# Second attention: the next batch's queries and keys made one fifth earlier on TensorE

## The chip, the core and the metric

The kernel runs on one core of one Trainium2 chip. The core has TensorE (PE, matrix products into eight PSUM banks), VectorE (DVE), ScalarE (ACT), GpSimd (POOL) and SyncE (SP, which issues most DMAs). Each engine runs its own queue of instructions in order; semaphores are all that ties the queues together. The metric is the time of one execution on the device, in microseconds, as the median of several runs. A profile of one execution gives the start and duration of every instruction.

## What is computed

Sixteen sequences (batches) of 256 tokens with 128 channels pass two layers. Each layer adds to the tokens the product of a mixing part (attention) and a gate (a mixture of experts). The change lies in the attention of the second layer, 16 heads of 8 channels, causal:

```python
def _L1_attn_ref(x, w_qkv, w_proj):
    N_HEAD = 16
    B, T, C = x.shape
    D = C // N_HEAD
    q, k, v = jnp.split(x @ w_qkv, 3, axis=-1)
    ...
    att = jnp.einsum('bhqd,bhkd->bhqk', q, k) * scale
    att = jnp.where(causal[None, None], att, jnp.finfo(att.dtype).min)
    att = jax.nn.softmax(att, axis=-1)
    y = jnp.einsum('bhqk,bhkd->bhqd', att, v)
    return y.transpose(0, 2, 1, 3).reshape(B, T, C) @ w_proj
...
x = x + s * g              # end of layer 0: the joins
xn = _layernorm(x, axis=-1)
s = _L1_attn_ref(xn, ...)
g = _silu(_L1_ffn_ref(xn, ...))
x = x + s * g
```

## The kernel before

A function `walk` sets the order of the work. Every engine calls it with its own functions under the same names, so one list of steps gives the program order of each queue. After layer 0 the list has these stages: the **joins** (`join`, `norm` and `norm_end` for eight groups of tokens: layer 0's results are added up, normalised and turned, and the router's logits are made), the **routing** of layer 1 (`route`), the **second scatter** (`scatter(1, e, 18)`: GpSimd sends token rows to their experts by 64 indirect DMAs in 18 portions, while `mf` splits layer 1's weights into two halves), and layer 1's experts.

Attention of the second layer is spread beside these stages in *fifths*. Step t has five fifths: `mha1(t, 0)`, `mha1(t, 1)`, `mha1(t, 2)`, `mha2(t, 0)` and `mha2(t, 1)`. Steps overlap by one batch: step t makes the first scores of batch t (`s1_four`, L762 and L765), whose maxima VectorE takes (L1758), and the second, turned scores of batch t-1 (`s2_four`, L785 to L792), whose exponentials ScalarE takes (`exps`, L1232). Fifths 0 to 19 (steps 0 to 3) lie beside the joins, 20 to 37 (steps 4 to 6 and the first three fifths of step 7) beside the second scatter, the rest beside the experts.

TensorE's `mha2(t, 0)` makes the values of batch t (`values1`, L736), the first half of the queries and keys of batch t+1 (`queries_keys1(t + 1, 0)`, L727, two banks), turns the maxima (`maxima_turned`, L771), and weighs the values of batch t-1 (`weigh`, L804 and L806, two banks). `mha2(t, 1)` makes the second half of the queries and keys (two more banks), and turns the weighed values of batch t-1 (`outputs_turned`, L817). `weigh` waits for all exponentials of batch t-1, `outputs_turned` for both copies of the weighed values out of PSUM: ScalarE's `weighed_moved` (L1239) and VectorE's (L1766). The first scores of batch t+1 wait for all four splits of its queries and keys.

ScalarE in the same two fifths: it copies the values (L1213), the two banks of the first half (`heads_hi`, L1205), the turned maxima (L1219) and the first weighed bank (L1239); then the second half's two banks (L1205). Its copy goes to one of two buffers, and waits until VectorE has split what lay there. VectorE: it splits the first half (`heads_split`, L1746), copies the second weighed bank (L1766), splits the second half (L1746), and takes the heads out of the turned values (L1777, L1779).

PSUM's banks are given out in turn from a ring of eight (`Ring.take`): who takes a bank waits for the last reader of what was in it eight takes before. The order in which TensorE takes banks therefore also sets these waits.

In the joins TensorE makes the router's logits (L411) and turns the normalised rows (L428) behind fifths 1 and 4 of a step. ScalarE's queue has the norm's squares there (L900, which wait for VectorE's mean, L1342), the copy of the turned rows (L939) and the gate's silu. Behind the logits VectorE chooses the experts (from L1398 on) after steps 1 and 3; the routing starts from the last choice. In the second scatter a portion of GpSimd's DMAs (L1894) waits for a fifth two portions earlier: for the second scores in fifths 0 to 2, for `weigh` in fifth 3, for `outputs_turned` in fifth 4.

Of the kernel before, what the change touches and what calls it, by code (L numbers as in the profile page):

```python
# [13 lines left out]
NT, NB, NG = 32, 16, 8  # L14
# [3 lines left out]
INV2PI = 0.15915494309189535  # L18
MAGIC = 12582912.0
EXP_LN, EXP_TANH, TANH_SIN = "natural_log_exp_and_others", "exp_and_others", "silu_and_others"  # L20
OUTPUTS_EARLY = 7
TICKS = (7, 8, 9, 0, 10, 11, 0, 12, 13, 0, 14, 15, 0, 16, 0, 17, 18, 19, 0)
S1_ROUNDS = ((0, (0, 1, 2, 3)), (1, (0, 1)), (1, (2, 3)))
S2_ROUNDS = ((0, (0, 1)), (0, (2, 3)), (1, (0, 1, 2, 3)))
# [43 lines left out]
def build(nc, A, out):  # L68
    with ExitStack() as ctx:
# [317 lines left out]
        def _(eng):  # L387
# [3 lines left out]
            def bank(key, *until):  # L391

                b, before = rings[0].take(*until)
                for w in before:
                    eng.wait_ge(*w)
                bank_of[key] = b
                return b
# [142 lines left out]
            def outputs(b):  # L540

                v, S = bufV[b % 3], bufS
                A4 = bufAT[b % 2].rearrange("p (u h c) -> p u h c", u=2, h=4)
                q4 = bufQ[b % 3].rearrange("p (h c) -> p h c", h=4)
                if b > 0:
                    eng.wait_ge(*o_y.at(b - 1))
                eng.wait_ge(*att_masked.at(b))
                for c in range(2):
                    for u in range(2):
                        for h in range(4):  # L550
                            mm(o_banks[c][32 * h:32 * h + 32, 64 * u:64 * u + 64], v[64 * c:64 * c + 64, u, h, c, :], A4[64 * c:64 * c + 64, u, h, :],
                               start=(u == 0), stop=(u == 0 and c == 0))
                for n in range(1, 4):
                    u, c = n // 2, n % 2
                    eng.wait_ge(*state.at(b, 2 * (n - 1)))
                    for h in range(4):
                        o = 128 * (n - 1) + 32 * h
                        i = mm(o_banks[c][32 * h:32 * h + 32, 64 * u:64 * u + 64], S[:, o:o + 32], q4[:, h, 64 * n:64 * n + 64], start=False)
                    if n > 1:
                        i.then_inc(o_mm.sem, 1)  # L560
# [14 lines left out]
            def gla(t, part):  # L575
                def at(b):
                    return 0 <= b < NB
# [7 lines left out]
                elif part == 1:  # L585
                    if at(t - 3) and t >= OUTPUTS_EARLY:
                        outputs(t - 3)
# [8 lines left out]
                else:  # L596
                    if at(t - 3) and t < OUTPUTS_EARLY:
                        outputs(t - 3)
# [117 lines left out]
            def queries_keys1(b, half):  # L716

                for n in (2 * half, 2 * half + 1):
                    k = bank(("qk1", b, n), m_qk_moved.at(b, n))
                    if n == 0:  # L720
                        eng.wait_ge(*n_moved.at(8 + b // 2))
                        if b == 0:
                            eng.wait_ge(*ld["qk"].at(0))
                            eng.wait_ge(*set_dve.at(0))
                    for z in range(2):
                        c = 128 * (2 * n + z)
                        j = mm(k[:, 256 * z:256 * z + 256], Wqk[:, c:c + 128], xnT[:, 256 * b:256 * b + 256])  # L727
                    j.then_inc(m_qk.sem, 1)

            def values1(b):  # L730
                k = bank(("v1", b), m_v_moved.at(b))
                if b == 0:
                    eng.wait_ge(*ld["v"].at(0))
                    eng.wait_ge(*set_pool.at(0))
                for u in range(2):
                    i = mm(k[:, 128 * u:128 * u + 128], xnT[:, 256 * b + 128 * u:256 * b + 128 * u + 128], Wv)  # L736
                i.then_inc(m_v.sem, 1)
# [13 lines left out]
            def s1_four(b, n):  # L751

                u, gs = S1_ROUNDS[n]
                Q, K = QT[b % 2], KT[b % 2]
                w = 128 * (u + 1)
                four = four_banks(("s1", b, n), lambda i: m_max.at(b, 4 * n + i), 5 * b + n in behind_experts)
                if n == 0:
                    eng.wait_ge(*m_qk_moved.at(b))
                for m, g in enumerate(gs):
                    for i, k in four:  # L760
                        p = slice(32 * i, 32 * i + 32)
                        mm(k[:, w * m:w * m + w], Q[p, g, 128 * u:128 * u + 128], K[p, g, 0:w], start=(m == 0), stop=False)  # L762
                for i, k in four:
                    kv_ = k[:, :].rearrange("p (n c) -> p n c", c=w)
                    mm(kv_[:, :, w - 128:w], identb, bc(negb, 1, [128, len(gs), 128]), start=False).then_inc(m_s1.sem, 1)  # L765
# [8 lines left out]
            def s2_four(b, n):  # L774

                kt_, gs = S2_ROUNDS[n]
                Q, K = QT[b % 2], KT[b % 2]
                q0, w = 128 * kt_, 256 - 128 * kt_
                four = four_banks(("s2", b, n), lambda i: m_exp.at(b, 4 * n + i), 5 * (b + 1) + n in behind_experts)
                if n == 0:  # L780
                    eng.wait_ge(*m_neg_moved.at(b))
                for m, g in enumerate(gs):
                    for i, k in four:
                        p = slice(32 * i, 32 * i + 32)
                        mm(k[:, w * m:w * m + w], K[p, g, q0:q0 + 128], Q[p, g, q0:256], start=(m == 0), stop=False)  # L785
                for m, g in enumerate(gs):
                    for i, k in four:
                        p = slice(32 * i, 32 * i + 4)
                        mm(k[:, w * m:w * m + w], selb[p, g, :], negT[p, q0:256], start=False, stop=False)
                for i, k in four:  # L790
                    kv_ = k[:, :].rearrange("p (n c) -> p n c", c=w)
                    mm(kv_[:, :, 0:128], identb, bc(negtb, 1, [128, len(gs), 128]), start=False).then_inc(m_s2.sem, 1)  # L792
# [27 lines left out]
            def heads_out(b):  # L820
                k = bank(("yt", b), m_yt_moved.at(b))
                eng.wait_ge(*m_y.at(b))
                for u in range(2):
                    i = eng.transpose(k[:, 128 * u:128 * u + 128], yt[:, 128 * u:128 * u + 128], ident)
                i.then_inc(m_yt.sem, 1)

            def project1(b):
                k = bank(("proj", b), s1_done.at(b))
                eng.wait_ge(*m_yt_moved.at(b))
                for u in range(2):  # L830
                    i = mm(k[:, 128 * u:128 * u + 128], yT[:, 128 * u:128 * u + 128], Wproj)
                i.then_inc(m_proj.sem, 1)

            def mha1(t, n):
                if t == 0 and n == 0:
                    queries_keys1(0, 0)
                    queries_keys1(0, 1)
                if t < NB:
                    s1_four(t, n)
                if 0 <= t - 1 < NB:  # L840
                    s2_four(t - 1, n)
                if n == 0 and 0 <= t - 2 < NB:
                    heads_out(t - 2)
                if n == 1 and 0 <= t - 2 < NB:
                    project1(t - 2)

            def mha2(t, part):
                if part == 0:
                    if t < NB:
                        values1(t)  # L850
                    if t + 1 < NB:
                        queries_keys1(t + 1, 0)
                    if t < NB:
                        maxima_turned(t)
                    if 0 <= t - 1 < NB:
                        weigh(t - 1, 0)
                        weigh(t - 1, 1)
                    return
                if t + 1 < NB:
                    queries_keys1(t + 1, 1)  # L860
                if 0 <= t - 1 < NB:
                    outputs_turned(t - 1)
# [424 lines left out]
        def _(eng):  # L1287
# [293 lines left out]
            def gla(t, part):  # L1581
                def at(b):
                    return 0 <= b < NB
                if part == 0:
                    if at(t - 1) and t < OUTPUTS_EARLY:
                        decays(t - 1)
                    if at(t - 3):
                        states(t - 3)
                    if at(t - 4) and t >= OUTPUTS_EARLY:
                        gated(t - 4)  # L1590
                    if at(t - 1) and t >= OUTPUTS_EARLY:
                        decays(t - 1)
                elif part == 1:
                    if at(t - 2):
                        masked(t - 2)
                    if at(t + 1):
                        gate_low(t + 1)
                    if at(t - 4) and t < OUTPUTS_EARLY:
                        gated(t - 4)
# [554 lines left out]
```

## Time and profile before

| what | us |
|---|---|
| median of 3 runs | 1014.22 (1012.45 to 1017.33) |
| the profiled execution | 1011.67 |
| its span, first to last instruction | 1009.8 |
| first matmul of L727 | 429.4 |
| joins with attention, steps 0 to 3 | 429 to 526 |
| routing of layer 1 | 526 to 551 |
| second scatter with attention, steps 4 to 6 and part of 7 | 551 to 651 |

All times of rows are microseconds from the start of the span. The timeline gives an instruction's start, its duration, engine, line, operation, operands and how often it came in a row; in brackets stands how long the engine had been idle before it, and which instruction released it ("remote" where the trace names none). Matmuls overlap one another, and their ends are modelled. The chain of waits follows the work that ended last backwards, from each step to what released it; it counts time that is not overlapped, so a group of matmuls is a little shorter there than in the timeline.

### The profile page before, as it was taken

How to read it: one execution, taken by the hardware profiler on the slowest of the kernel's cores; microseconds unless marked ns; L12 is line 12 of the kernel's file. 1: busy time of each engine (PE TensorE's matmuls, PEld its weight loads, DVE VectorE, ACT ScalarE, POOL GpSimd, SP SyncE). 2: the span in 40 equal slices, each digit the busy share in tenths (PEclk: the TensorE clock that was granted, in tenths of full speed). 3: DMA queues.
4: the chain of work that ended last, by engine and by line, in shares of the span. 5: the costliest groups of instructions: out<-in, count | busy, mean ns of one | idle time of the engine just before them, and what ended most of it. 6: DMA issues, size and time to landing. Idle time of an engine off the chain costs nothing.

```text
span 1009.8 us, 22725 instructions
## 1 busy us (share of the span) xinstructions
PE 746.5 (74%) x8837; PEld 578.7 (57%) x8854; DVE 650.1 (64%) x1222; ACT 630.8 (62%) x1187; POOL 456.5 (45%) x479
## 2 busy tenths in 40 slices
PE   6756567999999996078772876587978978888750
PEld 4534345788888886055451544365656756766540
DVE  5656444776676753776677544575677777787647
ACT  5653344777687654557550444466777878878775
POOL 5275554034434546100003656423457566656642
PEclk8767777999999999587795777889999999999975
DMA  9711111101111111700000523301111111111063
GB/s 311 291 45 50 54 48 44 43 23 49 47 36 47 49 46 36 195 1 2 1 2 14 187 82 88 92 1 33 29 38 34 40 41 38 34 41 28 19 162 110
DMA packets 62364, 63.87 MB, mean 63 GB/s; under 512 B 7378, under 2 KB 52322, under 8 KB 62132
## 3 DMA queue, kind: packets, MB, share of 16 engines
q1 hardware_dynamic: 53300, 43.99, 15.0%
q0 software_dynamic: 8960, 18.43, 5.6%
q8 instruction: 73, 1.20, 0.5%
q14 instruction: 31, 0.25, 0.1%
HBM read 31.84 MB, written 30.55 MB: 62 GB/s over the span
## 4 chain that ended last, share of the span: by engine, by line
PE 40%; DVE 20%; ACT 18%; issue 12%; another core or an unknown queue 6%; POOL 1%; DMA 1%; SPq 0%; ACTq 0%; DVEq 0%
ACT arena L1232 4%; PE bank L727 4%; PE bank L681 3%; PE bank L792 3%; PE bank L804 3%; ACT L887 2%; DVE arena L1758 2%; DVE arena L1524 2%; PE bank L495 2%; PE bank L537 2%; PE bank L496 2%; PE bank L497 2%; DVE arena L1645 2%; DVE arena L1665 2%
## 5 line engine op out<-in xcount | busy, mean ns | idle before, releaser
L1913 POOL DMA_INDIRECT ys<-arena x152 | 170.1, 1119 | 182.0 <-ACT arena L1161 54.0
L1894 POOL DMA_INDIRECT xs<-arena x128 | 128.7, 1006 | 74.6 <-issue 32.8
L1232 ACT ACTIVATE arena<-bank 128x512 f32<-128x512 f32 x192 | 99.0, 601 | 85.4 <-PE bank L792 52.6
L1758 DVE TENSOR_REDUCE arena<-bank 128x2 bf16<-128x512 f32 (+1 forms) x192 | 119.0, 681 | 39.3 <-PE bank L765 30.9
L667 PE MATMUL bank<-arena 128*128 128x128 bf16 x608 | 106.9, 221 | 11.4 <-DVE arena L1610 4.2
L668 PE MATMUL bank<-arena 128*128 128x128 bf16 x608 | 106.8, 221 | 0.0
L669 PE MATMUL bank<-arena 128*128 128x128 bf16 x608 | 106.8, 220 | 0.0
L887 ACT ACT_TABLE_LOAD x72 | 92.4, 1283 | 1.3
L1746 DVE SCALAR_TENSOR_TENSOR arena<-arena,bank 128x512 bf16<-128x512 bf16 x64 | 45.9, 745 | 68.6 <-ACT arena L1205 61.4
L667 PEld LDWEIGHTS bank<-arena 128*128 x608 | 60.5, 99 | 16.1 <-issue 10.8
L727 PE MATMUL bank<-arena 128*128 128x256 f32 x256 | 65.3, 401 | 0.9 <-issue 0.9
L668 PEld LDWEIGHTS bank<-arena 128*128 x608 | 60.0, 99 | 0.3
L669 PEld LDWEIGHTS bank<-arena 128*128 x608 | 59.8, 98 | 0.0
L1849 POOL TENSOR_TENSOR arena<-arena 128x4 f32<-128x4 f32 x16 | 16.1, 1009 | 87.3 <-DVE arena L1335 80.8
L697 PE MATMUL bank<-arena 128*128 x320 | 43.9, 296 | 14.7 <-POOL arena L1959 12.1
L1959 POOL TENSOR_TENSOR arena<-arena 128x1024 f32<-128x1024 f32 x19 | 44.8, 2355 | 21.0 <-ACT arena L1142 19.1
L727 PEld LDWEIGHTS bank<-arena 128*128 128x128 f32 x256 | 49.0, 201 | 8.7 <-issue 2.6
L697 PEld LDWEIGHTS bank<-arena 128*128 128x128 f32 x320 | 41.6, 209 | 17.8 <-issue 17.2
L762 PE MATMUL bank<-arena 32*128 32x256 bf16 (+1 forms) x512 | 22.4, 270 | 37.3 <-DVE arena L1746 15.3
L495 PE MATMUL bank<-arena 128*128 128x256 bf16 x128 | 39.9, 311 | 11.0 <-issue 9.2
L1205 ACT ACTIVATE arena<-bank 128x512 bf16<-128x512 f32 x64 | 36.5, 608 | 15.6 <-PE bank L727 14.9
L1954 POOL TENSOR_TENSOR arena<-arena 128x512 f32<-128x512 f32 x40 | 40.6, 1033 | 11.2 <-DVE arena L1665 11.2
(235 smaller groups left out, 2039.0 us busy)
## 6 DMA issues: line engine op xcount, KB each, us to landing
xs<-arena SPq DMA_DIRECT2D x19, 516.0 KB, 7.8
arena<-xs SPq DMA_DIRECT2D x38, 258.0 KB
arena<-ys SPq DMA_DIRECT2D x32, 256.0 KB, 5.1
arena<-in_MF SPq DMA_DIRECT2D x8, 512.0 KB
ys<-arena POOLq DMA_INDIRECT x152
arena<-in_x SPq DMA_DIRECT2D x8, 256.0 KB, 5.6
arena<-in_W SPq DMA_DIRECT2D x8, 256.0 KB, 3.1
xs<-arena POOLq DMA_INDIRECT x128
```

The lines of the kernel that those rows point to most:

```text
L495: mm(o, Wqk0[:, 0, c], X[:, 0, :], stop=False)
L667: mm(o, hi, b[:, 0, c4], stop=False)
L668: mm(o, hi, b[:, 1, c4], start=False, stop=False)
L669: i = mm(o, lo, b[:, 0, c4], start=False)
L697: i = mm(k[:, 128 * j:128 * j + 128], tb[g % 2][:, h0:h0 + 128], D, start=(c == 0), stop=(c == 1))
L727: j = mm(k[:, 256 * z:256 * z + 256], Wqk[:, c:c + 128], xnT[:, 256 * b:256 * b + 256])
L887: eng.preload_act_table_set(name)
L1232: act(PT[kt_][:, i, gs[0]:gs[0] + len(gs), :], bank_of["s2", b, n, i][:, :].rearrange("p (g q) -> p g q", q=w), ACT.Exp, scale=8 ** -0.5). ...
L1746: stt(T, hiT[n % 2], low_of[n // 2], bank_of["qk1", b, n][:, :], ALU.mult, ALU.add).then_inc(m_qk_moved.sem, 1)
L1758: red(negM[b % 2][:, u, 32 * i + gs[0]:32 * i + gs[0] + len(gs)], kv_, op=ALU.max, negate=True).then_inc(m_max.sem, 1)
L1894: eng.indirect_dma_start(xs[l][:, :], bass.IndirectOffsetOnAxis(ap=slot_i[l][:, m:m + 1], axis=0), xrow[:, t, :], None).then_inc(rows_move ...
L1913: eng.indirect_dma_start(ys[l][:, :], bass.IndirectOffsetOnAxis(ap=yid[g % 4][:, j:j + 1], axis=0), y[:, 128 * j:128 * j + 128], None).the ...
```

## The change

In steps 0 to 6, TensorE makes the first half of the next batch's queries and keys at the end of `mha1(t, 2)`, and the second half in `mha2(t, 0)`, in the place where the first half was. From step 7 on nothing is changed. The queues of the other engines stay as they were.

```diff
-OUTPUTS_EARLY = 7
+OUTPUTS_EARLY, AHEAD = 7, 7
@@ TensorE, mha1(t, n)
                 if n == 1 and 0 <= t - 2 < NB:
                     project1(t - 2)
+                if n == 2 and t < AHEAD:
+                    queries_keys1(t + 1, 0)
@@ TensorE, mha2(t, part), part 0
                     if t < NB:
                         values1(t)
                     if t + 1 < NB:
-                        queries_keys1(t + 1, 0)
+                        queries_keys1(t + 1, 1 if t < AHEAD else 0)
@@ part 1
-                if t + 1 < NB:
+                if AHEAD <= t < NB - 1:
                     queries_keys1(t + 1, 1)
```

TensorE's queue in step 0 of the joins, before (L727: queries and keys, four matmuls to a half; L736 the values; L771 the turned maxima; L411 and L428 the logits and the norm):

```order
L762 MATMUL bank<-arena 128x256 x8
L765 MATMUL bank<-arena 128x2x128 x4
L736 MATMUL bank<-arena 128x128 x2
L727 MATMUL bank<-arena 128x256 x4
L771 MATMUL bank<-arena 128x128 x2
L727 MATMUL bank<-arena 128x256 x4
L411 MATMUL bank<-arena 128x16 x4
L428 MATMUL bank<-arena 128x128 x4
```

The second half stands behind the turned maxima, and the logits stand behind it. The same place in the changed kernel:

```order
L762 MATMUL bank<-arena 128x256 x8
L765 MATMUL bank<-arena 128x2x128 x4
L727 MATMUL bank<-arena 128x256 x4
L736 MATMUL bank<-arena 128x128 x2
L727 MATMUL bank<-arena 128x256 x4
L771 MATMUL bank<-arena 128x128 x2
L411 MATMUL bank<-arena 128x16 x4
L428 MATMUL bank<-arena 128x128 x4
```

Both halves now stand ahead of the turned maxima, one of them ahead of the values.

In step 1, the first in which a batch is weighed, TensorE's queue changes at two places. The first is behind the second scores of batch 0 (L789, L792), with the lines that come or go marked:

```order
 L789 MATMUL bank<-arena 128x128 x16
 L792 MATMUL bank<-arena 128x512 x4
+L727 MATMUL bank<-arena 128x256 x4
 L736 MATMUL bank<-arena 128x128 x2
 L727 MATMUL bank<-arena 128x256 x4
```

The half that stood behind the values is now the second one, and the first stands ahead of them. The second place is behind `weigh` (L804, L806), ahead of the turned outputs (L817):

```order
 L804 MATMUL bank<-arena 32x256 x4
 L806 MATMUL bank<-arena 32x128 x4
-L727 MATMUL bank<-arena 128x256 x4
 L817 MATMUL bank<-arena 128x128 x8
 L411 MATMUL bank<-arena 128x16 x4
```

The turned outputs now follow `weigh` directly. Steps 2 to 6 change in the same way (without L411 and L428 in steps 4 to 6).

## Rows read from the trace of the kernel before

**Rows 1.** Windows: busy time (and count) by engine, TensorE's granted clock, DMA share, GB/s.

```profile
core 0: us, PE busy (x) PEld busy (x) DVE busy (x) ACT busy (x) POOL busy (x), PEclk, DMA share, GB/s
429.00:526.00 97.00, 77.30 (x828) 55.05 (x828) 65.51 (x129) 62.19 (x160) 7.23 (x12) 0.84 0.01 2
551.00:651.00 100.00, 73.81 (x789) 45.59 (x790) 51.71 (x88) 41.37 (x81) 61.22 (x66) 0.77 0.35 109
...
498.00:506.00 8.00, 8.00 (x98) 6.43 (x96) 3.90 (x7) 5.29 (x12) 0.00 (x0) 1.00 0.01 2
624.10:627.40 3.30, 3.22 (x10) 2.78 (x11) 1.81 (x4) 2.01 (x6) 2.38 (x4) 0.50 0.76 206
```

**Rows 2.** Chain of waits, steps 1 and 2: start, time, what.

```profile
477.72 0.61 ACT arena L1205
478.35 0.75 DVE arena L1746
...
498.72 1.73 PE bank L727 x8
...
505.23 0.87 PE bank L817 x8
```

**Rows 3.** Timeline of VectorE, steps 1 and 2.

```profile
475.83 0.69 DVE L1766 COPY arena<-bank 128x512 f32<-128x512 f32 x1 [1.45 <-PE bank L806]
...
479.02 0.25 DVE L1777 RECIPROCAL arena<-bank 128x16 f32<-128x16 f32 x1
...
500.77 1.41 DVE L1746 SCALAR_TENSOR_TENSOR arena<-arena,bank 128x512 bf16<-128x512 bf16 x2 [1.82 <-ACT arena L1205]
503.37 0.69 DVE L1766 COPY arena<-bank 128x512 f32<-128x512 f32 x1 [1.20 <-PE bank L806]
505.03 1.61 DVE L1746 SCALAR_TENSOR_TENSOR arena<-arena,bank 128x512 bf16<-128x512 bf16 x2 [0.97 <-ACT arena L1205]
```

**Rows 4.** Timelines of ScalarE and TensorE, step 2.

```profile
502.07 0.60 ACT L1239 ACTIVATE arena<-bank 128x512 f32<-128x512 f32 x1 [0.57 <-PE bank L806]
504.40 0.60 ACT L1205 ACTIVATE arena<-bank 128x512 bf16<-128x512 f32 x1 [1.73 <-PE bank L727]
...
505.06 1.04 PE L817 MATMUL bank<-arena 128*128 128x128 f32 x8
```

**Rows 5.** Timelines of TensorE, VectorE and ScalarE, step 0.

```profile
448.64 0.27 PE L771 MATMUL bank<-arena 128*128 128x128 bf16 x2 [3.84 <-DVE arena L1758]
...
451.05 1.72 PE L411 MATMUL bank<-arena 128*128 128x16 f32 x8
...
451.92 0.75 DVE L1746 SCALAR_TENSOR_TENSOR arena<-arena,bank 128x512 bf16<-128x512 bf16 x1 [0.68 <-ACT arena L1205]
...
456.12 0.17 DVE L1342 TENSOR_SCALAR arena<-arena 128x4 f32<-128x4 f32 x1
...
456.95 0.39 ACT L900 ACTIVATE arena<-arena 128x128 f32<-128x128 f32 x1
```

**Rows 6.** Timelines of VectorE, TensorE and ScalarE, steps 4 to 6.

```profile
574.26 0.69 DVE L1766 COPY arena<-bank 128x512 f32<-128x512 f32 x1 [1.43 <-PE bank L806]
...
577.70 0.41 PE L762 MATMUL bank<-arena 32*128 32x128 bf16 x16 [0.69 <-DVE arena L1746]
...
579.56 0.61 PE L792 MATMUL bank<-arena 128*128 128x256 bf16 x4
...
599.10 0.64 PE L804 MATMUL bank<-arena 128*32 128x256 f32 x8 [0.24 <-issue]
...
625.20 3.03 PE L727 MATMUL bank<-arena 128*128 128x256 f32 x8
...
584.65 2.06 ACT L1232 ACTIVATE arena<-bank 128x512 f32<-128x512 f32 x4 [6.93 <-remote]
```

**Rows 7.** Timeline of GpSimd, steps 4 and 5.

```profile
574.50 0.96 POOL L1894 DMA_INDIRECT xs<-arena  x1 [2.12 <-PE bank L806]
...
582.07 0.96 POOL L1894 DMA_INDIRECT xs<-arena  x1 [0.30 <-issue]
...
585.00 0.96 POOL L1894 DMA_INDIRECT xs<-arena  x1 [1.97 <-remote]
```

## The prediction

> **What bounds the kernel now.** I read the windows first. The change touches two stretches: the joins (429 to 526 us) and the second scatter (551 to 651 us). In both, TensorE has the most busy time, 77.30 of 97 us and 73.81 of 100 us, but VectorE (65.51) and ScalarE (62.19) follow closely in the joins [rows 1]. So the stretches are a loop in which the engines hand work to each other, and the question is what lies on the loop. Between them stands the routing, which starts from the last logits of the joins; what the joins gain or lose is therefore passed on whole. The second scatter ends with attention's fifth 37 beside the last row transfers that wait on attention, so its end moves with attention too.
>
> The chain of waits gives the loop's order. In batch step t=1 of the joins it runs from the second half of the next batch's queries and keys (L727) to ScalarE's copy (L1205) and VectorE's split (L1746). In t=2 the first half is on it with 1.73 us, and TensorE then follows itself up to L817 at 505.23 [rows 2]. So a half is on the path for one of two reasons: TensorE has work behind work, or ScalarE and VectorE wait for it. ScalarE's wait of 1.73 us for that second half is visible [rows 4], and VectorE's of 0.97 us behind it [rows 3].
>
> **What the change does, part by part.** Nothing is added or removed: the same matmuls of L727 run in either kernel. The first half moves from behind `values1` to the end of fifth 2, which is only ahead of `values1`: no other work of TensorE lies between. The second half moves from behind `weigh` to ahead of `maxima_turned` and `weigh`. That is the step that counts. ScalarE's and VectorE's queues stay as they were.
>
> *First half.* It passes `values1` alone. ScalarE takes the values first, and now gets them one half (1.73 us) later; it still has its four exponentials to do then, so I cost this at nothing. If that cover were gone, VectorE's first splits would come later, ahead of which it idles anyway (1.82 us in step 2 [rows 3]). The bank waits change with the order (second half and `maxima_turned` now wait for an exponential of the step before); those exponentials start as the half begins, and I cost it at nothing too.
>
> *Second half, delay.* `weigh` and all behind it starts later by the half's time: 1.73 us in step 2 [rows 2], where the granted clock was 1.00, the upper of its two levels (2.4 GHz) [rows 1]. Where TensorE stood idle ahead of `weigh`, that idle time covers part: 0.24 us in step 5, none in steps 1 to 4 and 6 [rows 6]. Where the lower level (1.2 GHz) was granted, a half is dearer: in step 6, at 0.50, it took 3.03 us [rows 1, 6]. Bounds: 1.5 to 3.0 us; I take 1.73, the row of the stretch with the higher mean clock (0.84 against 0.77 [rows 1]) and of a step without stalls.
>
> *Second half, gain.* Let C be the start of VectorE's copy of the weighed values (L1766), which comes right behind `weigh`. Before, from C to the heads (L1777) took 475.83 to 479.02, 3.19 us [rows 3]: copy, then 0.97 us of waiting for ScalarE, then the two splits. Now ScalarE has copied the second half by the time VectorE wants it: its copy of the other weighed half (L1239) starts at 502.07, 1.30 us ahead of C at 503.37 [rows 3, 4], and the two copies of 0.60 us end some 0.4 us after C, while the first is wanted at C+0.6. So VectorE runs copy (0.69) and two splits without a wait (1.41, as the row at 500.77 [rows 3]), less two overlaps of 0.08: heads at C+1.94. That is 1.25 us less. In the scatter, where nothing stands between `outputs_turned` and the next scores, the scores start at C+3.44 (574.26 to 577.70, 0.14 us behind the split [rows 6]); now at C+0.61+1.41+0.14 = C+2.16, 1.28 us less.
>
> *A new wait.* `outputs_turned` (L817) waits for that copy of VectorE. Before, the second half lay in between and covered it: L817 started at C+1.69 (503.37 to 505.06 [rows 3, 4]) and never waited. Now it starts when the copy is done, C+0.69+0.14 = C+0.83. Queued behind it on TensorE are the logits, the turned norm (both joins only) and the next scores; ScalarE and VectorE wait for those. So on TensorE's own path a step goes 1.73+0.83-1.69 = +0.87 us.
>
> *Step 0.* Here nothing is weighed yet. TensorE waited 3.84 us for VectorE's last maximum before `maxima_turned` (448.64 to 448.91), and made the second half between that and the logits at 451.05 [rows 5]. Now both halves fit into the wait. Behind it the logits (L411) come 2.1 us earlier, and with them the turned norm that ScalarE takes. VectorE's splits end at about 451.4 (ScalarE's second copy waits for the buffer) in place of 451.92+0.75 = 452.67 [rows 5], so what VectorE does next, up to L1342, comes 1.3 us earlier. ScalarE's squares (L900, at 456.95) wait for L1342, which had ended at 456.29 [rows 5], 0.66 us before: so the squares gain the smaller of 2.1 and 1.3+0.66, about 2.0 us. Everything up to step 1's `weigh` hangs on ScalarE there. Bounds: 1.3 to 2.1 us gained; I take 2.0.
>
> **The sum.** Step 0: -2.0. Steps 1 and 3, each followed by VectorE's choosing of experts, go by VectorE's path: 1.73-1.25 = +0.48 each. Step 2 goes by TensorE's path (logits, norm, then ScalarE's exponentials): +0.87. The joins come to -0.2 us. Steps 4 and 6 of the scatter: 1.73-1.28 = +0.45 each, step 5 with its 0.24 us of cover +0.2. The scatter comes to +1.1 us. Together +0.9 us: 1011.67 becomes 1012.6 for the profiled execution. That execution lies 2.55 us under the median of the runs shown, 1014.22, so against the median I say **1015.1 us**. ScalarE's visible waits for L727 nearly vanish, and the time does not.
>
> One doubt stands in the scatter stretch. TensorE's rows there end ahead of what they release: the scores' last block (L792) ends by its row at 580.17, but ScalarE's exponentials start at 584.65 after 6.93 us of waiting for a source that is not named [rows 6]. What holds the completions back for 4.5 us I can't tell from the trace; I take it as a delay from the start of the scores and so unchanged.
>
> **The rivals.**
> 1. *TensorE's own queue sets every step* from 1 on, not VectorE's: 6 x 0.87 - 2.0 = +3.2, 1017.4 us. For it: in the chain of step 2 TensorE follows itself from 498.72 to 505.23 [rows 2]. Against: in the scatter the scores wait for VectorE's split (0.69 us [rows 6]). The Trainium skill's Perfetto Trace Analysis, section Optimizing Tensor Performance, speaks for this one: independent matmul groups should rotate through banks so that the evacuation of one overlaps the matmuls of the next, and the group that did this behind `weigh` is the one taken away. By the rule the uncovered copy decides; by the rows VectorE's queue hides half of it.
> 2. *Slower: the scatter's queue hands the delay on.* GpSimd's train of scatters starts when `weigh` is done (574.50, after 2.12 us of waiting), runs its last of seven at 582.07 and then waits 1.97 us for the scores [rows 7]. The held completions of the scores come 1.6 us behind the end of that train. If the train holds them, they are later by the half's full time in steps 4 to 6 instead of by 0.2 to 0.45: at 1.73, 1.73 and 3.03 us [rows 2, 6], +6.5 us, less 0.2 from the joins: 1020.5 us. It decides from 1.75 us a step on. For it: the coincidence. Against: GpSimd waits for the scores, so the order may be the reverse, and 1.97 us of its own idle time would take up the delay.
> 3. *Faster: the delay is covered.* Were `weigh` held by the exponentials and not by TensorE's queue, steps 1 to 6 would gain 1.25 to 1.28 us each and step 0 2.0: -9.6 us, 1004.6. Against: only one step of six shows idle time there, 0.24 us.
>
> **How the numbers follow.** Forecast 0.58, TensorE's queue 0.18, scatter's queue 0.12, covered 0.07; 0.05 is left for mixtures on either side. About 0.5% (5.1 us) is what a measurement of this kernel can tell from no change. The forecast and rival 1 lie within it; the slower side is rival 2 and a remainder, the faster side rival 3 and a remainder: faster 0.09, same 0.77, slower 0.14. For the range I leave out rivals 2 and 3. Downwards it takes step 0 in full and nothing lost behind it (-2.0), and as much again for the runs, of which the lowest lay 1.8 us under its median: 1010.5. Upwards it takes rival 1 with two halves at the lower level (2 x 1.3): +5.8, 1020.0.
>
> **What will show it.** Right: ScalarE's wait for L727 ahead of L1205 is gone in steps 1 to 6; L817 waits about 0.8 us for VectorE's L1766; `weigh` starts some 1.7 us later against the scores before it; the two splits follow the copy without a gap; the turn of step 0 leaves L411 2 us earlier. Wrong: a scatter stretch longer by over 4 us (rival 2), or one that shrinks (rival 3); a step 0 that gains nothing, by which the total would be about +3; or a granted clock that falls elsewhere, which no row here can tell.

## The result and the profile after

The changed kernel takes **1020.73 us** (median of 22 runs, 1016.25 to 1024.54) against 1014.60 us for the kernel before on the same chip: ratio 1.0055 [1.0036, 1.0073]. By the ratio it is slower by some 5.6 us, a little more than the half per cent that the prediction had called measurable; its median lies 0.7 us above the prediction's range. The profiled execution has a span of 1019.3 us against 1009.8.

Windows of the changed kernel (columns as in [rows 1]): the joins, the second scatter and a piece of step 2.

```profile
429.00:526.00 97.00, 77.56 (x812) 53.64 (x812) 63.15 (x125) 62.34 (x160) 7.23 (x12) 0.82 0.01 1
551.00:660.50 109.50, 76.36 (x790) 46.75 (x791) 52.85 (x91) 41.36 (x82) 63.02 (x69) 0.73 0.32 101
...
484.00:498.00 14.00, 10.70 (x97) 6.81 (x98) 8.75 (x18) 8.43 (x24) 2.41 (x4) 0.51 0.01 1
```

The joins look as before. In the scatter some 790 matmuls, as many as before, take 109.5 us in place of 100. From here on "the scatter stretch" means the time from the first scores of step 4 (L762) to the first matmul of layer 1's experts (L622). TensorE's timeline has the two ends, first in the kernel before (551.42 to 651.49, 100.07 us):

```profile
551.42 0.29 PE L762 MATMUL bank<-arena 32*128 32x128 bf16 x3
...
651.49 0.30 PE L622 MATMUL bank<-arena 128*128 128x128 f32 x1
```

and in the changed one (553.01 to 660.80, 107.79 us):

```profile
553.01 0.29 PE L762 MATMUL bank<-arena 32*128 32x128 bf16 x3
...
660.80 0.42 PE L622 MATMUL bank<-arena 128*128 128x128 f32 x1
```

So in this pair of executions 7.7 of the span's 9.5 us arise there. By steps (scores to scores) the changes are -0.9 us in step 4, +3.5 in step 5, +2.3 in step 6 and +2.8 behind the scores of step 7.

**What came as the working said.** VectorE's timeline of the changed kernel, steps 2 and 3, answers to [rows 3]:

```profile
501.62 1.41 DVE L1748 SCALAR_TENSOR_TENSOR arena<-arena,bank 128x512 bf16<-128x512 bf16 x2 [3.41 <-ACT arena L1207]
505.33 0.69 DVE L1768 COPY arena<-bank 128x512 f32<-128x512 f32 x1 [2.30 <-PE bank L806]
...
525.37 0.69 DVE L1768 COPY arena<-bank 128x512 f32<-128x512 f32 x1 [2.23 <-PE bank L806]
525.98 1.40 DVE L1748 SCALAR_TENSOR_TENSOR arena<-arena,bank 128x512 bf16<-128x512 bf16 x2
527.29 0.25 DVE L1779 RECIPROCAL arena<-bank 128x16 f32<-128x16 f32 x1
```

(In the changed file ScalarE's, VectorE's and GpSimd's lines stand two further down: L1768 is the copy, L1748 the split, L1234 the exponentials, L1896 the row scatter.) Copy and splits follow each other without a gap, and the heads start at C+1.92, where 1.94 was forecast. TensorE's timeline has the new wait and the turn of step 0 (answers to [rows 4] and [rows 5]):

```profile
448.84 1.04 PE L411 MATMUL bank<-arena 128*128 128x16 f32 x8
...
506.17 1.06 PE L817 MATMUL bank<-arena 128*128 128x128 f32 x8 [0.91 <-DVE arena L1768]
```

`outputs_turned` (L817) now waits 0.90 us for the copy in each of the six steps (forecast "about 0.8"), and the logits of step 0 start at 448.84 in place of 451.05, 2.2 us earlier. ScalarE's waits for L727 are gone in steps 1 to 6.

**What did not.** ScalarE's and GpSimd's timelines around step 5's scores answer to [rows 6] and [rows 7]. ScalarE:

```profile
586.55 2.06 ACT L1234 ACTIVATE arena<-bank 128x512 f32<-128x512 f32 x4 [9.03 <-remote]
```

GpSimd:

```profile
576.45 0.96 POOL L1896 DMA_INDIRECT xs<-arena  x1 [2.44 <-PE bank L806]
...
584.03 0.96 POOL L1896 DMA_INDIRECT xs<-arena  x1 [0.30 <-issue]
586.89 0.95 POOL L1896 DMA_INDIRECT xs<-arena  x1 [1.91 <-remote]
```

The copy C in that step, from VectorE's timeline:

```profile
576.21 0.69 DVE L1768 COPY arena<-bank 128x512 f32<-128x512 f32 x1 [1.75 <-PE bank L806]
```

TensorE:

```profile
578.43 0.40 PE L762 MATMUL bank<-arena 32*128 32x128 bf16 x16 [0.31 <-DVE arena L1748]
...
593.58 0.52 PE L789 MATMUL bank<-arena 4*128 4x128 bf16 x9
595.28 0.25 PE L789 MATMUL bank<-arena 4*128 4x128 bf16 x3 [1.18 <-issue]
595.99 0.21 PE L789 MATMUL bank<-arena 4*128 4x128 bf16 x1 [0.46 <-issue]
596.72 0.33 PE L789 MATMUL bank<-arena 4*128 4x128 bf16 x3 [0.52 <-issue]
```

The scores start at 578.43, a mere 0.7 us later in the span than before (577.70). But the exponentials that wait for them start 8.1 us behind that instead of 6.95, after 9.03 us of waiting where it was 6.93. In between GpSimd's train of seven scatters has run from 576.45 to 584.99, beginning 2.0 us ahead of the scores instead of 3.2, since it is released by the second weighed bank. Its end and the exponentials lie 1.56 us apart, as before (583.03 and 584.65, 1.62). From C to the exponentials it is 10.34 us (576.21 to 586.55), before 10.39 (574.26 to 584.65): what the scores gained behind C goes into waiting. And in the next train TensorE's own rows are torn apart, with idle time that the trace calls issue.

### The profile page after: what moved, and what is told of

The parts are those of the page before. It is cut to its first block, busy times and chain, and to the rows that moved or that the text cites. A ratio compares the mean times of both kernels' runs of the same rounds, so it can differ in the third digit from the quotient of the medians.

```text
span 1019.3 us, 22725 instructions
## 1 busy us (share of the span) xinstructions
PE 752.1 (74%) x8837; PEld 580.0 (57%) x8854; DVE 649.5 (64%) x1222; ACT 630.6 (62%) x1187; POOL 456.5 (45%) x479
## 4 chain that ended last, share of the span: by engine, by line
PE 40%; DVE 21%; ACT 17%; issue 14%; another core or an unknown queue 5%; POOL 1%; DMA 1%; SPq 0%; ACTq 0%; DVEq 0%
ACT arena L1234 4%; PE bank L727 4%; PE bank L681 3%; PE bank L792 3%; PE bank L804 2%; ACT L889 2%; DVE arena L1526 2%; PE bank L697 2%; PE bank L495 2%; PE bank L497 2%; PE bank L537 2%; PE bank L765 2%; DVE arena L1667 1%; PE bank L525 1%
## 5 line engine op out<-in xcount | busy, mean ns | idle before, releaser
L1896 POOL DMA_INDIRECT xs<-arena x128 | 128.1, 1001 | 79.3 <-issue 33.0
L1234 ACT ACTIVATE arena<-bank 128x512 f32<-128x512 f32 x192 | 98.7, 600 | 93.4 <-PE bank L792 53.6
L1748 DVE SCALAR_TENSOR_TENSOR arena<-arena,bank 128x512 bf16<-128x512 bf16 x64 | 45.1, 743 | 69.4 <-ACT arena L1207 61.4
L727 PE MATMUL bank<-arena 128*128 128x256 f32 x256 | 66.3, 406 | 3.1 <-issue 2.0
L727 PEld LDWEIGHTS bank<-arena 128*128 128x128 f32 x256 | 50.2, 205 | 12.0 <-issue 3.3
L762 PE MATMUL bank<-arena 32*128 32x256 bf16 (+1 forms) x512 | 22.9, 274 | 44.8 <-ACT arena L1234 21.8
L804 PE MATMUL bank<-arena 128*32 128x256 f32 x512 | 43.2, 398 | 1.6 <-ACT arena L1234 0.9
```

The lines of the kernel that those rows point to most:

```text
L804: mm(k[32 * i:32 * i + 32, 256 * m:256 * m + 256], V[:, 0, 4 * g + i, :], PT[0][:, i, g, :], start=(m == 0), stop=False)
L1234: act(PT[kt_][:, i, gs[0]:gs[0] + len(gs), :], bank_of["s2", b, n, i][:, :].rearrange("p (g q) -> p g q", q=w), ACT.Exp, scale=8 ** -0.5). ...
L1896: eng.indirect_dma_start(xs[l][:, :], bass.IndirectOffsetOnAxis(ap=slot_i[l][:, m:m + 1], axis=0), xrow[:, t, :], None).then_inc(rows_move ...
```

## Experiments

The theory now (A): while GpSimd issues a train of row scatters, TensorE's sequences of short matmuls are held up; the change starts the trains later against the scores, so more of the scores and their weighted exponents fall under them. The rival (B): TensorE's own longer queue (0.87 us a step) and its clock. Times are ratios to the kernel before, measured beside it, with 95% intervals; 0.001 is 1.0 us. "Scatter" is the stretch defined above, from one profiled execution each.

**One part of the change at a time.** The first four edits are shown against the changed kernel. Joins alone (steps 0 to 3):

```diff
-OUTPUTS_EARLY, AHEAD = 7, 7
+OUTPUTS_EARLY, AHEAD = 7, 4
```

> The change in batch steps 0 to 3 (the joins) alone; the second scatter (steps 4 to 6) keeps the order of the kernel before. By the prediction's sum this is -0.2 us against the kernel before; by the trace of the changed kernel, whose joins ended about 1.6 us late with a lower granted clock in step 2, it is +1.6. Theory A (GpSimd's train of scatters holds the completions of TensorE's short matmuls, so that the delay of a half is handed on in full in the scatter): the loss sits in steps 4 to 6, so this kernel stands within 2 us of the one before and the stretch from the scores of step 3 to the end of the scatter has the old length (about 100 us). Rival B (TensorE's own queue sets every step, +0.87 each): -2.0 + 3 x 0.87 = +0.6 here.

Measured: 1.0011 [0.9984, 1.0039], scatter 101.85 us. Scatter alone:

```diff
-OUTPUTS_EARLY, AHEAD = 7, 7
+OUTPUTS_EARLY, AHEAD = 7, (4, 5, 6)
...
-                if n == 2 and t < AHEAD:
+                if n == 2 and t in AHEAD:
...
-                        queries_keys1(t + 1, 1 if t < AHEAD else 0)
+                        queries_keys1(t + 1, 1 if t in AHEAD else 0)
...
-                if AHEAD <= t < NB - 1:
+                if t not in AHEAD and t < NB - 1:
```

> The change in batch steps 4 to 6 (the second scatter) alone; the joins keep the order of the kernel before. Theory A (the train holds the completions): +6 to +8 us against the kernel before, all of it between the scores of step 4 and the end of the scatter, with ScalarE's wait ahead of its exponentials at about 9 us in place of 6.9. Rival B (TensorE's own queue): 3 x 0.87 = +2.6. The prediction's sum: +1.1.

Measured: 1.0036 [1.0014, 1.0058], scatter 107.55 us. So the scatter's steps alone bring a loss, and the joins alone can't be told from no change. The loss in time is 3.7 us (1.4 to 5.9), though, where the one trace has 7.5: single traces don't give its size.

Now the halves, in all of steps 0 to 6. First half alone:

```diff
-                    if t + 1 < NB:
-                        queries_keys1(t + 1, 1 if t < AHEAD else 0)
+                    if AHEAD <= t < NB - 1:
+                        queries_keys1(t + 1, 0)
...
-                if AHEAD <= t < NB - 1:
+                if t + 1 < NB:
                     queries_keys1(t + 1, 1)
```

> The first half of the change alone, in steps 0 to 6: the first half of the next batch's queries and keys moves ahead of the values, the second stays behind the weighing, so that the weighed values are ready when they were. The prediction costs this half at nothing: within 1 us of the kernel before, and its scatter stretch (from the first scores of step 4 to the first matmul of layer 1's experts) within 2 us of the 100.07 us of the kernel before. Theory A (the train's start, which hangs on the second weighed bank, decides): the same, since the train starts no later. Rival B (anything that moves behind the scores costs 5 us or more): 105 us or more.

Measured: 0.9995 [0.9969, 1.0021], scatter 100.64 us. Second half alone:

```diff
-                if n == 2 and t < AHEAD:
-                    queries_keys1(t + 1, 0)
...
-                        queries_keys1(t + 1, 1 if t < AHEAD else 0)
+                        queries_keys1(t + 1, 0)
+                    if t < AHEAD:
+                        queries_keys1(t + 1, 1)
```

> The second half of the change alone, in steps 0 to 6: the first half stays behind the values, the second follows it, ahead of the turned maxima and the weighing. Since the first half alone cost nothing, theory A gives what the whole change gave: +4 to +7 us, a scatter stretch (first scores of step 4 to the first matmul of layer 1's experts) of 105 to 109 us. Rival: the loss needs both halves ahead of the values (the banks change hands otherwise): within 2 us of the kernel before.

Measured: 1.0055 [1.0019, 1.0091], scatter 108.02 us. The half that costs is the one that now stands ahead of `weigh`.

**The train's start alone.** The kernel before, TensorE's order untouched, with fifth 3's scatters released 1 us later:

```diff
-                return m_s2.at(t - 1, 4 * r + 3) if r < 3 else m_pv.at(t - 1) if r == 3 else m_ot.at(t - 1)
+                return m_s2.at(t - 1, 4 * r + 3) if r < 3 else m_qk.at(t + 1, 2) if r == 3 else m_ot.at(t - 1)
```

> The kernel before, in which the seven scatters of fifth 3 of a step start only when the first bank of the second half of the queries and keys behind the weighing is done, 0.9 to 1.2 us later; TensorE's, ScalarE's and VectorE's queues stay those of the kernel before. Theory A: the held completions come later by as much, 3 steps of 0.9 to 1.2 us = +2.7 to +3.6 us in the scatter, and up to +6 if the trains lose their gap of 1.97 us too. Rival B: that gap takes the delay up, and the time stays that of the kernel before, within 1 us.

Measured: 1.0037 [1.0011, 1.0064], scatter 107.29 us. This is the strongest single run: no instruction of TensorE, ScalarE or VectorE has moved in its queue, the joins take what they took (114.16 us against 114.32 from the scores of step 0 to those of step 4), and the scatter loses 7.2 us in the trace (3.8 us, 1.1 to 6.5, in the time). GpSimd's timeline, step 4 to 5:

```profile
572.95 0.96 POOL L1894 DMA_INDIRECT xs<-arena  x1 [3.17 <-PE bank L727]
...
580.73 0.95 POOL L1894 DMA_INDIRECT xs<-arena  x1 [0.30 <-issue]
583.44 0.96 POOL L1894 DMA_INDIRECT xs<-arena  x1 [1.76 <-remote]
```

and ScalarE's:

```profile
583.10 2.07 ACT L1232 ACTIVATE arena<-bank 128x512 f32<-128x512 f32 x4 [7.98 <-remote]
```

The train starts 2.15 us ahead of the scores (at 575.10), and the exponentials come 8.0 us behind them, as in the changed kernel. GpSimd's idle time of 1.76 us did not take the delay up: it lies behind the train, waiting for the same scores.

Released later still (`m_qk.at(t + 1, 3)`):

> The kernel before, with the trains of fifth 3 later still: released by the last bank of the second half of the queries and keys, 0.9 us behind the one of the run with the late train (whose scatter stretch was 107.29 us against 100.07). If the loss grows with the delay, +2.7 us more: about 110 us. If it is a step that the pattern of trains and scores jumps by, 105 to 108 us again.

Measured: scatter 106.73 us, in a single execution. So the loss was not seen to grow with the delay. Trains of eleven form here, and ScalarE's first exponentials of step 5 break through in the middle of one (GpSimd's scatters run without a gap from 577.64 to 591.82):

```profile
584.19 2.06 ACT L1232 ACTIVATE arena<-bank 128x512 f32<-128x512 f32 x4 [5.25 <-remote]
593.68 2.07 ACT L1232 ACTIVATE arena<-bank 128x512 f32<-128x512 f32 x4 [7.15 <-remote]
```

The next round then waits until 1.9 us behind the train's end. "The completions come when the train ends" is therefore too strict a rule; that a running train holds them up is what remains.

The changed kernel with the train released earlier, by the first weighed bank:

```diff
-                return m_s2.at(t - 1, 4 * r + 3) if r < 3 else m_pv.at(t - 1) if r == 3 else m_ot.at(t - 1)
+                return m_s2.at(t - 1, 4 * r + 3) if r < 3 else m_pv.at(t - 1, 0) if r == 3 else m_ot.at(t - 1)
```

> The changed kernel, in which the seven scatters of fifth 3 of a step start when the first of the two weighed banks is done and not the second, about 1.5 us earlier; nothing else moves. Theory A: the held completions of the scores follow the end of the train, so the wait of the exponentials shrinks from 9.1 to about 7.6 us and the scatter stretch by 3 x 1.5 = 4.5 us against the changed kernel, to about +1.5 us above the kernel before. Rival B (TensorE's queue or the granted clock set the steps; the train only follows): GpSimd just waits longer for the scores, and the time stays that of the changed kernel, within 1 us.

Measured: 1.0034 [1.0004, 1.0063], scatter 102.08 us. In the trace the exponentials of step 5 come 5.3 us behind the scores (582.81 to 588.12) and most of the scatter's loss is gone there; in the time the interval overlaps that of the changed kernel, so alone it proves little.

**No train beside attention.** All 64 scatters wait for the last fifth:

```diff
-                for m in range(64 * i // n, 64 * (i + 1) // n):
+                for m in range(64 * i // n, 64 * (i + 1) // n) if l == 0 else range(64) if i == n - 1 else ():
```

> The kernel before, in which all 64 row scatters of the second scatter wait until its last fifth, so that attention's steps 4 to 7 run without any train of GpSimd beside them (the rows are sent in some 80 us behind them, so the whole time says nothing; the stretch from the first scores of step 4 to those of step 7 does, 83.45 us in the kernel before). Theory A (a running train holds the completions of TensorE's short matmuls): ScalarE's exponentials follow the end of the scores' rows within 1 us in place of 4.5, so the stretch is 3 x 3 to 3 x 4.5 us shorter, 70 to 75 us. Rival B (the delay belongs to the scores themselves): 83 us as before.

> The changed kernel with the same edit: no train beside attention's steps 4 to 7. The stretch from the first scores of step 4 to those of step 7 was 88.40 us in the changed kernel and 83.45 us in the one before. Theory A (the loss of the scatter goes through the train): against the kernel before with this edit the stretch is longer by at most the prediction's +1.1 us, or even shorter. Rival B (loss by TensorE's own queue and clock): longer by about 5 us here too.

Windows from the scores of step 4 to those of step 7, the kernel before as it was:

```profile
551.42:634.87 83.45, 63.77 (x665) 40.07 (x665) 42.27 (x71) 36.39 (x70) 52.65 (x57) 0.77 0.36 112
```

with this edit:

```profile
551.71:615.66 63.95, 54.69 (x665) 34.94 (x665) 42.09 (x71) 37.02 (x70) 0.00 (x0) 0.89 0.28 92
```

and the changed kernel with it:

```profile
550.63:615.08 64.45, 52.25 (x664) 33.88 (x664) 41.31 (x72) 36.06 (x70) 0.00 (x0) 0.92 0.27 91
```

Both theories had the size of the first wrong: 63.95 us, against 83.45 with trains, so a step takes 21 us in place of 28, and the trains cost attention 6.5 us a step even in the kernel before. TensorE's busy time makes 9.1 of the 19.5 us, at a granted clock of 0.89 in place of 0.77; the rest is idle time. Between the two orders there is +0.5 us in three steps (the clock stands a little higher in the second, 0.92), where with trains it is +4.95. TensorE's and ScalarE's timelines of the first show what a step is without a train:

```profile
573.95 0.40 PE L762 MATMUL bank<-arena 32*128 32x128 bf16 x16 [0.69 <-DVE arena L1746]
...
575.81 0.61 PE L792 MATMUL bank<-arena 128*128 128x256 bf16 x4
```

```profile
576.13 1.57 ACT L1232 ACTIVATE arena<-bank 128x512 f32<-128x512 f32 x3 [2.16 <-PE bank L792]
```

The exponentials start as the scores' last row runs, 2.2 us behind the first scores, and the wait names its source (L792) instead of "remote".

What of a train does it? The next two kernels also send the rows last. In one each scatter's old place holds a memset on GpSimd, in the other the old fifths send scatters of 8 bytes a row in place of 516. The dots stand for the full rows' sending at the end and its counts:

```diff
+                if l == 1 and i < n - 1:
+                    for m in range(64 * i // n, 64 * (i + 1) // n):
+                        eng.wait_ge(ids_set.sem, 6 + m)
+                        eng.memset(arena[:, X2 - 1024:X2], 0.0).then_inc(ids_set.sem, 1)
...
```

```diff
+                if l == 1 and i < n - 1:
+                    for m in range(64 * i // (n - 1), 64 * (i + 1) // (n - 1)):
+                        eng.wait_ge(rows_moved[m % 16].sem, 64 + 16 * (m // 16))
+                        eng.indirect_dma_start(xs[1][:, :], bass.IndirectOffsetOnAxis(ap=slot_i[1][:, m:m + 1], axis=0),
+                                               xrow[:, m % 32, 0:2], None).then_inc(rows_moved[m % 16].sem, 16)
...
```

> The kernel before, with the row scatters last as above, and in each one's old place a memset of 128x1024 on GpSimd (about 1 us) that writes to memory nobody reads. If what holds the completions is GpSimd being busy or its port to memory, the stretch from the scores of step 4 to those of step 7 and ScalarE's waits of 6.9 us come back (about 83 us); if it is the issuing of transfers, it stays as without trains (70 to 75 us).

> The kernel before with the 64 full scatters last, and in the old fifths 64 scatters that send only the first two words of each row (8 bytes in place of 516); the full rows overwrite them. If the bytes or the transfer engines hold TensorE's completions, steps 4 to 6 take about the 21 us that they took without trains; if the issuing of a scatter of 128 rows does, they take about 28 us as before.

The same windows, with memsets:

```profile
552.31:615.16 62.85, 51.00 (x664) 33.35 (x664) 42.09 (x71) 37.02 (x70) 47.50 (x51) 0.96 0.28 93
```

and with short rows:

```profile
553.10:643.12 90.02, 65.28 (x665) 40.24 (x665) 42.57 (x71) 36.61 (x70) 53.88 (x57) 0.75 0.21 66
```

GpSimd is busy for 47.50 us with memsets and nothing is held (62.85 us); 8 bytes a row hold as 516 do (90.02 us, with trains of up to eight). So it is neither GpSimd's being busy nor the bytes, but the scatters of 128 rows as such. Whether GpSimd's issuing of them does it, or the queue's work on 128 transfers each, these runs don't separate. A scatter's row lasts 0.96 us with either length. The Trainium skill says why (Perfetto Trace Analysis, section DMA Instruction — SWDGE (GPSIMD)): the profiled end of such an instruction is when its descriptors are written, not when the data has moved; the equal durations agree.

**Versions.** Trains released earlier still, in the kernel before: by the values, and fifth 4 by the first weighed bank.

```diff
-                return m_s2.at(t - 1, 4 * r + 3) if r < 3 else m_pv.at(t - 1) if r == 3 else m_ot.at(t - 1)
+                return m_s2.at(t - 1, 4 * r + 3) if r < 3 else m_v.at(t) if r == 3 else m_pv.at(t - 1, 0)
```

> The kernel before with the row scatters paced otherwise: fifth 3 of a step is released by the values of the step (ahead of the weighing) in place of the second weighed bank, fifth 4 by the first weighed bank in place of the turned outputs, so that both trains run beside the long fp32 matmuls and end when the scores start. Theory A: the exponentials' waits of 6.9 us shrink to about 4 and each of the three steps is 2 to 3 us shorter, -6 to -9 us, faster than both kernels. Rival B: no change, within 1 us.

Measured: 1.0105 [1.0065, 1.0144], scatter 106.13 us: the clearest miss of theory A's sum. The train (569.59 to 578.14) now runs beside the weighing, and TensorE's timeline shows that falling apart:

```profile
573.59 0.60 PE L806 MATMUL bank<-arena 128*32 128x128 f32 x8
574.49 0.38 PE L804 MATMUL bank<-arena 128*32 128x256 f32 x1 [0.29 <-issue]
575.20 0.64 PE L804 MATMUL bank<-arena 128*32 128x256 f32 x4 [0.33 <-issue]
576.63 0.41 PE L804 MATMUL bank<-arena 128*32 128x256 f32 x2 [0.79 <-issue]
...
578.06 0.39 PE L806 MATMUL bank<-arena 128*32 128x128 f32 x3 [0.81 <-issue]
```

The weighing takes 8.0 us (571.84 to 579.88) where it took 2.8 without trains: it is itself a sequence of many matmuls, and a train can't be hidden beside it.

Step 0 alone (`AHEAD = 1`), and step 0 with the train released by the first weighed bank:

> The change in batch step 0 alone, where nothing is weighed yet and no train runs; steps 1 to 6 keep the order of the kernel before. The prediction's term for step 0: -2.0 us against the kernel before (the scores of step 1 came 2.1 us earlier in the changed kernel's trace). If ScalarE's squares or the routing take it up: 0.

> The change in step 0 alone, and in the scatter fifth 3 released by the first weighed bank in place of the second, with TensorE's order of the kernel before. Theory A: the train that starts 1.5 us earlier ends earlier and the completions with it, up to -1.5 us in each of three steps, with step 0's -2.0 together -2 to -6.5 us. But beside trains released by the values the weighing itself took longer (steps of 31 us); if the second weighed bank already suffers here, the steps get longer and the whole lands at 0 to +5.

Measured: 0.9981 [0.9951, 1.0010] with a scatter of 101.57 us, and 0.9971 [0.9948, 0.9994] with one of 100.95 us. The second is 0.3% faster than the kernel before; the first can't be told from it. Their medians, 1011.17 and 1010.84 us, lie so close that the earlier train can't be credited with any of it.

**The changed kernel again.**

> The changed kernel once more, for the spread of single executions. If its 107.79 us in the scatter stretch and +1.7 us in the joins are the change's doing, both come back; by the theory of the train the first does (105 to 109 us) and the second, which followed a lower granted clock in step 2, may be anything from -2 to +2 us.

Measured: one execution of 1018.35 us, scatter 103.92 us, joins 116.30. So single executions of one kernel differ by 4 us in the scatter. The groups still stand apart: 100.07, 100.64, 101.57 and 101.85 us where the train starts as it did; 103.92, 107.55, 107.79 and 108.02 with the second half ahead of the weighing; 106.73 and 107.29 with the train alone late. The steadiest sign is the time from the first scores to ScalarE's exponentials in steps 5 and 6: 6.9 to 7.0 us in all four traces of the first group, 8.0 to 8.1 in all four of the second and in the first late train (the later one, whose exponentials break through, has 5.3).

The clock of rival B can be read from the same stretch. The kernel with step 0 alone and the earlier train, and the one with the second half alone:

```profile
551.07:652.02 100.95, 77.36 (x791) 46.34 (x791) 51.53 (x87) 42.32 (x83) 62.21 (x68) 0.72 0.35 109
556.13:664.15 108.02, 74.88 (x790) 46.65 (x790) 51.43 (x87) 42.16 (x83) 61.38 (x68) 0.75 0.33 102
```

The shorter stretch has the lower granted clock (0.72 against 0.75) and the busier TensorE, so the clock doesn't set the difference.

## Why the prediction was wrong

The step that failed is "Second half, delay", the 1.73 us by which `weigh` was to start later, where it enters the scatter's sum ("1.73-1.28 = +0.45 each, step 5 with its 0.24 us of cover +0.2"). From a step's first scores to its `weigh`, steps 4 to 6 took 0.8, 5.7 and 3.8 us longer (0.8, 3.1 and 3.5 in the second execution of the changed kernel). Behind the scores of step 7, where the sum has nothing, there are 2.8 us more. So the scatter came to +7.7 us in the traces (+3.9 in the second), and to +3.7 (1.4 to 5.9) in the time of the kernel with the scatter's steps alone, in place of +1.1. The delay was sized without the trains: the prediction's one doubt, the held completions, was put down "as a delay from the start of the scores and so unchanged". It was not unchanged: 6.95 us became 8.1, because the train starts with `weigh` and the scores moved towards it. The rest of the loss lies in the rounds behind, where rows are torn apart as shown above.

- **Second half without trains; gain; the new wait.** Right. With the rows last, the changed order brings `weigh` 1.8, 1.3 and 1.0 us later behind the scores in steps 4 to 6, and the next scores 1.2 us nearer to it in each; together 0.5 us in three steps, less than the +1.1. With trains too the scores of step 5 start 2.22 us behind C (576.21 to 578.43, worked out as 2.16), and L817 waits 0.90 us.
- **First half at nothing.** Right: 0.9995 [0.9969, 1.0021] for it alone, 1.0055 [1.0019, 1.0091] for the other.
- **Step 0, -2.0 us.** Right in the trace: ScalarE's squares (L902 there, L900 before [rows 5]) start at 454.79 in place of 456.95, 2.16 us earlier. In the time it isn't told from nothing: step 0 alone measured -1.9 us, with an interval from -5.0 to +1.0.
- **Joins, -0.2 us.** Agrees on the mean, though the spread is larger than the term. From the scores of step 0 to those of step 4 the one pair of traces gave +1.7 us, but the five traces with the whole change in the joins average 115.4 us and the eight with the old order 115.5, the ones from 114.0 to 116.6, the others from 114.2 to 118.0. The spread goes with the granted clock of step 2. Over 14 us there it was 0.51 in the changed kernel, near the lower level (1.2 GHz) throughout, and 0.63 in the kernel before. But the kernel with the change in the joins alone has 0.76 and the short joins (113.99 us), and two kernels with the old order there have 0.55 and 0.57 and the long ones (117.95 and 116.55 us), so the order alone doesn't decide which. The window of the kernel with the joins alone:

```profile
484.83:498.83 14.00, 9.98 (x106) 6.69 (x107) 9.65 (x19) 10.08 (x27) 2.41 (x4) 0.76 0.00 1
```

- **Rival 1 (TensorE's queue, 1017.4).** The wait that it needed came in every step; its sum did not. The Trainium skill's Perfetto Trace Analysis, section Optimizing Tensor Performance, wants evacuation overlapped by other matmuls; the trace agrees that it no longer is (0.90 us a step), and that VectorE's gain behind it pays for most.
- **Rival 2 (the scatter's queue hands the delay on, 1020.5).** It comes nearest to what happened, and had a chance of 0.12. It named the place and the release, and the late train alone (scatter 107.29 us) shows the mechanism. Its argument against fell: GpSimd's idle time lies behind the train and stayed (1.91 us against 1.97 [rows 7]). That its 1020.5 lies so near the measured median is luck: its price was a half's time in each of three steps, while the trace has -0.9, +3.5, +2.3 and +2.8 us, and a further delay of the train was not seen to cost more.

The evidence for it stood in the profile: 4.5 us between the end of a row and what it releases, a wait without a named source, and a train whose end kept a fixed distance from it. A delay that couldn't be explained was put into the sum as a constant.

What stays open is how a train of scatters holds TensorE up (late instructions, memory or late semaphores: no run tests them), why the loss jumps instead of growing, and why one train of eleven let the scores through midway. Nor is all of TensorE's work held: under the train of 576.45 in the changed kernel L817 ends at 578.12 by its row, and VectorE's L1779, which reads what it made, starts at 578.13.

## What to carry to other kernels

Before moving work on one engine, list every queue that is paced by its results, the transfer issuers too: here one wait on the weighed bank released a train of scatters, and the train's place against the scores cost more (3.8 us for a delay of 1 us in each step) than the whole reordering was to cost (0.9 us). Where a row ends long before its waiter starts, find out what else runs in that time before treating the difference as a constant. Make a reordering only in the steps where its gain was found (here step 0, in the trace), and judge differences of a few microseconds by several executions.

## What the runs showed of the hardware

Trains of row scatters issued by GpSimd hold up attention's short matmuls on TensorE: three steps of attention take 63.95 us without and 83.45 us beside them, though the matmuls are the same and none of them reads the rows. Memsets on GpSimd for 47.50 us do not do it, and scatters of 8 bytes a row do. Where the rows themselves show it, TensorE advances in small groups that start 0.71 us apart or a multiple of that (574.49, 575.20, 576.63, 578.06 above; 595.28, 595.99, 596.72 in the changed kernel).
